# One-hots that read the row of numbers from PSUM instead of SBUF, in two edge passes of a graph network

**Trace summary.** The page is one execution under the profiler, slowest core; times in us unless marked ns, Lnnn a source line. Parts: engine busy times, 40 slices in busy tenths (PEclk is TensorE's granted clock), DMA queues, the critical chain, the costliest instruction groups (busy, mean ns, idle before and its releaser), DMA issues. The chain is left out here.

```text
span 10346.9 us, 201388 instructions
## 1 busy us (share of the span) xinstructions
PE 6014.8 (58%) x48262; PEld 4806.6 (46%) x48262; DVE 5448.8 (53%) x22952; ACT 2303.4 (22%) x7603; POOL 7517.2 (73%) x7523
## 2 busy tenths in 40 slices
PE   3444444456554545447672998998996454454444
PEld 2333333344222222236662887887885333333334
DVE  6666666655666666657771222223225444444468
ACT  3555556641000000020000002002003232232210
POOL 5777777776777777777777775775774777777766
PEclk9555555567566666668776998998996555555567
DMA  4444442213333333326662664564663333333345
GB/s 135 139 134 131 130 120 59 60 38 87 65 63 65 62 65 63 65 68 152 152 151 60 184 178 139 177 182 134 181 181 108 105 103 107 104 104 107 102 168 181
DMA packets 896620, 1192.82 MB, mean 115 GB/s; under 512 B 386144, under 2 KB 736174, under 8 KB 883502
## 3 DMA queue, kind: packets, MB, share of 16 engines
q1 hardware_dynamic: 598512, 954.90, 29.9%
q0 software_dynamic: 235520, 180.40, 9.8%
q10 hardware_dynamic: 62496, 56.50, 2.0%
HBM read 897.30 MB, written 293.84 MB: 115 GB/s over the span
## 5 line engine op out<-in xcount | busy, mean ns | idle before, releaser
L511 POOL DMA_INDIRECT gathered_p<-table_l,index_p x3136 | 3101.9, 989 | 984.1 <-issue 905.0
L578 PE MATMUL chunk_sum_p<-onehot_p,gathered_p 128*48 128x128 f32 x6272 | 1395.2, 398 | 1661.3 <-issue 1257.7
L1176 POOL DMA_INDIRECT gathered_p<-table_l,index_p x1632 | 1560.4, 956 | 653.2 <-issue 475.0
L578 PEld LDWEIGHTS chunk_sum_p<-onehot_p,gathered_p 128*48 128x48 f32 x6272 | 1062.1, 184 | 2059.0 <-issue 1513.6
L2095 POOL DMA_INDIRECT bins<-binned_p,row_index_p x1568 | 1526.5, 974 | 520.7 <-issue 462.8
L1207 PE MATMUL block_sum_p<-parts_p,counts_p 128*128 128x144 bf16 x19992 | 1325.1, 230 | 0.0
L1207 PEld LDWEIGHTS block_sum_p<-parts_p,counts_p 128*128 128x128 fp8e4 x19992 | 1287.4, 100 | 42.4 <-issue 42.4
L138 POOL DMA_INDIRECT cells<-count_p,cell_index_p x1024 | 1031.2, 1007 | 345.1 <-issue 239.7
L2113 PE MATMUL hid_ps_p<-attr_t_p,filter_w_p 80*96 80x256 f32 x784 | 425.6, 647 | 956.9 <-DMA attr_t_p<-in_ea_t 956.9
L1265 DVE TENSOR_TENSOR accT_p<-accT_p,chunk_sum_p 48x128 f32 x408 | 114.2, 280 | 1367.5 <-PE chunk_sum_p L1197 1318.6
L1010 PE MATMUL pairs_p<-window_p,turned_hot_p 128*128 128x119 f32 x3136 | 517.3, 324 | 310.6 <-DVE turned_hot_p L1068 310.5
(11 more groups left out here) (270 smaller groups left out, 10283.0 us busy)
## 6 DMA issues: line engine op xcount, KB each, us to landing
counts_p<-cells SPq DMA_DIRECT2D x408, 784.0 KB
cells<-zero_cells_row_p SPq DMA_DIRECT2D x68, 1568.0 KB
line_p<-in_dst_lines SPq DMA_DIRECT2D x392, 256.0 KB
dst_b_p<-in_dst_lines SPq DMA_DIRECT2D x98, 1024.0 KB
gathered_p<-table_l,index_p POOLq DMA_INDIRECT x4768
bins<-zero_cells_row_p SPq DMA_DIRECT2D x98, 777.0 KB
bin_p<-bins SPq DMA_DIRECT2D x98, 777.0 KB, 5.2
attr_p<-in_attr SPq DMA_DIRECT2D x98, 384.0 KB
```

Of the source, the lines that this page charges most:

```text
L511: pool.indirect_dma_start(gathered[c][:, j, :], None, table, bass.IndirectOffsetOnAxis(ap=index[c // HC][:, t:t + 1], axis=0),).then_inc(r ...
L578: mm = pe.matmul(chunk_sum[c % PB][0:F, 0:WIN], gathered[c][:, j, 0:F], onehot[c % OH][:, j, :], start=(j == 0), stop=(j == 3))
L1176: pool.indirect_dma_start(gathered[c][:, j, :], None, table_l2, bass.IndirectOffsetOnAxis(ap=index[c // HC][:, t:t + 1], axis=0),).then_in ...
```

**Timings so far.**

- median of 3 runs: 10,351.04 us (10,340.81 to 10,356.05)
- profiled execution: 10,348.7 us, span 10,346.9 us
- GpSimd (POOL) busy: 7,517.2 us, 73% of the span
- TensorE (PE) busy: 6,014.8 us, 58%
- VectorE (DVE) busy: 5,448.8 us, 53%
- ScalarE (ACT) busy: 2,303.4 us, 22%

**Computes.**

```python
def _L0_gnn_ref(node_feat, edge_feat, src, dst, eps):
    m = jax.nn.relu(node_feat[src] + edge_feat)
    neigh = jax.ops.segment_sum(m, dst, num_segments=N_NODES)
    return (1.0 + eps[0]) * node_feat + neigh
...
def _L1_gnn_ref(inputs, norm, weight1, weight2, bias1, bias2, src, dst, rel_type):
    h1 = jax.nn.relu(jnp.einsum('ni,rij->nrj', inputs, weight1) + bias1)
    h2 = jnp.einsum('nrj,rjo->nro', h1, weight2)
    msg = h2[src, rel_type] * norm
    agg = jax.ops.segment_sum(msg, dst, num_segments=inputs.shape[0])
    return jax.nn.relu(agg + bias2)
...
# layer 3 (cut): a logit per edge, and a sum by source
    adapt_logit = jnp.sum(ei * (ej @ adaptW.T), axis=-1, keepdims=True)
    agg = jax.ops.segment_sum(msg, src, num_segments=N)
```

**Modification.** In both edge passes VectorE first copies `iota`, the numbers 0..127, into a PSUM bank, and the one-hots read that copy. To free the bank in layer 1, the pair products use one bank in place of two, so the second product of a step waits until the first is copied out. Apart from that, edges that overflow their bin go to 32 groups of spare rows of `bins` in place of one.

```diff
+    IN_FLIGHT = 4 * CPS
-    bins = dram("bins", [TRASH + P, RW // 2])
+    bins = dram("bins", [TRASH + IN_FLIGHT * P, RW // 2])
...
+                numbers_made = sem(ctx, "numbers_made")
...
-                    pair_ps = [ps(ctx, f"pair_ps{k}") for k in range(2)]
+                    pair_ps = ps(ctx, "pair_ps")
+                    numbers = ps(ctx, "numbers")[:, 0:P]
...
                     histogram = ps(ctx, "histogram")
+                    numbers = ps(ctx, "numbers")[:, 0:P]
...
                                     for b in range(BPS):
-                                        pe.wait_ge(copied, s * BPS + b + 1)
-                                        pe.matmul(pair_ps[b % 2][:, 0:NZ], type_hot[:, b * P:(b + 1) * P],
+                                        pe.wait_ge(copied, s * BPS + b + 2)
+                                        pe.matmul(pair_ps[:, 0:NZ], type_hot[:, b * P:(b + 1) * P],
                                                   logits[:, :], start=True, stop=True).then_inc(found, 1)
...
                         dve.sem_inc(sum_added, PB)
+                        dve.tensor_copy(numbers, iota[:, :]).then_inc(numbers_made, 1)
+                        dve.wait_ge(numbers_made, 1)
...
-                                oh = dve.tensor_scalar(bin_hot[c % 4][:, j, :], iota[:, :],
+                                oh = dve.tensor_scalar(bin_hot[c % 4][:, j, :], numbers,
                                                        bin_of[:, bass.ds(q * 4 + j, 1)], None, ALU.is_equal)
...
-                                        oh = dve.tensor_scalar(onehot[c % OH][:, j, :], iota[:, :],
+                                        oh = dve.tensor_scalar(onehot[c % OH][:, j, :], numbers,
                                                                rel_col[:, bass.ds(t, 1)], None, ALU.is_equal)
                                     else:
-                                        oh = dve.tensor_scalar(onehot[c % OH][:, j, :], iota[:, :],
+                                        oh = dve.tensor_scalar(onehot[c % OH][:, j, :], numbers,
                                                                rel_col[:, bass.ds(t, 1)],
                                                                scale_col[:, bass.ds(t, 1)], ALU.is_equal, ALU.mult)
...
-                                        dve.tensor_scalar(cell_hi[c % 2][:, j, :], iota[:, :],
+                                        dve.tensor_scalar(cell_hi[c % 2][:, j, :], numbers,
                                                           src_hi[:, bass.ds(t, 1)], None, ALU.is_equal)
-                                        oh = dve.tensor_scalar(cell_lo[c % 2][:, j, :], iota[:, :],
+                                        oh = dve.tensor_scalar(cell_lo[c % 2][:, j, :], numbers,
                                                                src_lo[:, bass.ds(t, 1)],
                                                                other_end[:, bass.ds(t, 1)], ALU.is_equal, ALU.mult)
...
-                                    act.activation(made_rows[:, b, :], pair_ps[b % 2][:, 0:NZ],
+                                    act.activation(made_rows[:, b, :], pair_ps[:, 0:NZ],
                                                    ACT.Copy).then_inc(copied, 1)
...
+                trash = sb(ctx, "trash", [P, IN_FLIGHT])
...
+                        dve.tensor_scalar(trash[:, :], iota[:, 0:IN_FLIGHT], float(P), spare[:, 0:1], ALU.mult, ALU.add)
...
-                        dve.tensor_scalar(bin_row[:, :], place[:, :], spare[:, 0:1], None, ALU.min).then_inc(place_step, 2)
+                        dve.tensor_tensor(bin_row[:, :].rearrange("p (r k) -> p r k", k=IN_FLIGHT),
+                                          place[:, :].rearrange("p (r k) -> p r k", k=IN_FLIGHT),
+                                          trash[:, :].unsqueeze(1).broadcast_to([P, T // IN_FLIGHT, IN_FLIGHT]),
+                                          ALU.min).then_inc(place_step, 2)
```

More of the change, by code:

```diff
@@ L521, in _ @@
                             pe.wait_ge(emb_loaded, 32)
-                            pe.matmul(pair_ps[0][0:ZD, 0:NZ], adapt[:, :], emb_t[:, :], start=True, stop=True
+                            pe.matmul(pair_ps[0:ZD, 0:NZ], adapt[:, :], emb_t[:, :], start=True, stop=True
                                       ).then_inc(emb_product, 1)
                             pe.wait_ge(emb_copied, 1)
-                            pe.matmul(pair_ps[1][0:NZ, 0:NZ], emb_t[:, :], ab[:, :], start=True, stop=True
+                            pe.matmul(pair_ps[0:NZ, 0:NZ], emb_t[:, :], ab[:, :], start=True, stop=True
                                       ).then_inc(emb_product, 1)
@@ L640, in _ @@
                             dve.wait_ge(emb_product, 1)
-                            dve.tensor_copy(ab[:, :], pair_ps[0][0:ZD, 0:NZ]).then_inc(emb_copied, 1)
+                            dve.tensor_copy(ab[:, :], pair_ps[0:ZD, 0:NZ]).then_inc(emb_copied, 1)
                             dve.wait_ge(emb_product, 2)
-                            dve.tensor_copy(logits[:, :], pair_ps[1][0:NZ, 0:NZ]).then_inc(emb_copied, 1)
+                            dve.tensor_copy(logits[:, :], pair_ps[0:NZ, 0:NZ]).then_inc(emb_copied, 1)
                             dve.tensor_scalar(has_edge[:, :], degree[:, :], 0.0, None, ALU.is_gt).then_inc(cheb_step, 1)
```

**Effect.** Change in run time: -1.1%.

| | before | after |
|---|---|---|
| median | 10,347.58 us (4 runs) | 10,233.10 us (4 runs, 10,229.65 to 10,256.05) |
| ratio after / before | | 0.9891, 95% interval 0.9877 to 0.9905 |
| profiled execution, span | 10,348.7, 10,346.9 us | 10,256.05, 10,254.2 us |

The account below looks back on a forecast made before the run. The prediction took GpSimd's row gathers to bound the edge passes of layers 0 and 1. Removing 3,136 x (989 - 950) ns = 122 us, all on the path, with VectorE's added time fitting its waits, gave 10,235 us, range 10,195 to 10,300 us.

Parts of the forecast that it names:

- GpSimd sets the pace: Edge passes of layers 0 and 1: GpSimd's 3,136 row gathers, 3,101.9 us, set the pace; the engines behind mostly wait.
- The surplus over 950 ns per gather, 122 us, goes: Edge passes of layers 0 and 1: 3,136 gathers fall from 989 to 950 ns, saving 122 us, all on the path.
- VectorE pays some 0.06 us per one-hot and has room: Layer 0: twelve one-hots cost about 0.7 us more per 5.2 us chunk, against about 1.1 us of waiting; layer 1 has more room.
- the slower rival: Longer PSUM start-up adds 0.15 us per one-hot; VectorE limits layer 0 at some 5.5 us per chunk; chance of slower 0.06.
- A one-hot at the double rate holds GpSimd off: Edge passes: SBUF-to-SBUF one-hots at VectorE's faster rate hold GpSimd off SBUF; gathers take 1.02 us, against 0.94 without one-hots.
- The single pair bank lies beside the path: Layer 1: the shared pair bank makes TensorE wait for one ScalarE copy per step, beside the path.
- The spare rows cost nothing: Rows for edges that overflow their bin: no cost that the prediction could see.

**Why the prediction was right.**

The main cause: before, VectorE made its one-hots from SBUF to SBUF at the double rate, and GpSimd, whose row gathers set the pace of both passes, was held off meanwhile. At the plain rate it isn't: the gathers fell from 989 to 955 ns. ("Double" and "plain" name the two kinds of one-hot, 273 and 336 ns in layer 0.) With all one-hots put back to SBUF the kernel took 10,366.88 us; with eight of layer 0's twelve and four of layer 1's eight reading SBUF at the plain rate, and the others PSUM, it took 10,232.75 us, the same as the changed kernel (10,233.10 us, from 10,347.58 us). So for the one-hots tried, where the numbers lie doesn't count. That it is the rate, and not the form of the operation that has it, is the reading that fits; the runs changed both together.

- *GpSimd sets the pace.* Right: layers 0 and 1 became shorter by 41.4 and 64.1 us and GpSimd's busy time in them fell by 42.3 and 64.1 us, while VectorE worked 251 and 170 us more. (Each figure is from one profiled execution.)
- *The surplus over 950 ns per gather, 122 us, goes.* Right in kind, a little large. The gathers fell from 989 to 955 ns, 106.0 us in the traces; the medians of all runs differ by 114.5 us. The profiled execution was the changed kernel's slowest: in two other runs that leave layer 0 as changed, its stretch took 1,985.6 and 1,986.4 us and not 1,998.1 us. Layer 1's now average 946 ns and have no surplus left (between 2,450 and 4,350 us); layer 0's average 964 ns (between 90 and 2,060 us; 956 ns in those two runs). The long ones that remain go with the add of the edge attributes, which has two operands in SBUF: between 600 and 1,400 us all 40 gathers over 0.97 us overlap that add (up to 1.18 us), though the other 123 that overlap it don't get longer; 209 that met the count one-hots alone averaged 0.954 us. That the add holds them was not tried.
- *VectorE pays some 0.06 us per one-hot and has room.* Right: the median of layer 0's first one-hot went from 273 to 336 ns, bin_hot's from 274 to 334 ns. The wait for gathered rows in layer 0 shrank from 418.0 to 165.6 us over 1,900 us and was not used up. So VectorE did not become the limit of layer 0, and the slower rival, in which it does and the kernel takes 10,410 us, did not come.
- *A one-hot at the double rate holds GpSimd off.* Right for both kinds of layer 1, but not alike, which the prediction left open. Layer 1's bin_hot alone, put back to SBUF, gives back 66 us of its stretch and its scaled one-hots alone, those that place the edges, 17 us; the predicted sum didn't depend on the split. What the prediction did not see is that the holding goes both ways: with the scaled one-hots back, 268 of them ran over their median by 29.9 us in all, most of them until just after a gather's end, and the gathers by 17.7 us; with bin_hot back the gathers ran over by 63.0 us and bin_hot by 18.6 us.
- *The single pair bank lies beside the path.* Right for the changed kernel: TensorE's pair products waited 20.7 us in total for ScalarE's copies in layer 1, and GpSimd's gathers were at 0.95 us with issue gaps of 0.30 us throughout. Alone, in the kernel before, it made a ratio of 1.0002 (0.9993 to 1.0011).
- *The spare rows cost nothing.* Right as far as the runs show: all that follows layer 1 took 5,886.6 us before and 5,887.7 to 5,888.9 us in three runs that have the spare rows. In the profiled executions of the changed kernel and of the run with SBUF at the plain rate it took 5,898.8 and 5,899.9 us; each was the slowest of its four, by 21 and 16 us over the next.

The Trainium skill, SBUF — State Buffer, section "Who interferes with whom", says that VectorE in a two-port mode and GpSimd take a shared port pair by turns, each for a whole instruction, and that a VectorE instruction with at most one SBUF input outside those modes does not contend. The runs agree with the second part: 0.95 us under plain-rate one-hots from SBUF. On the first part they agree in that either engine can be the one that is held, the gather at 1.66 us in place of 0.94 and the one-hot until 0.05 us after a gather's end; but some gathers were held for more than one instruction, the longest by 0.72 us beside a run of four that took 0.86 us.

The Trainium skill, VectorE: DVE Perf Modes, section "Why PSUM operands drop a tier", has fp32 from PSUM run at the plain rate. The trace agrees as far as it goes: layer 0's first one-hot took 336 ns from PSUM and 273 ns from SBUF.

**What to carry to other kernels.**

Where GpSimd issues the gathers that set the pace, look at the mean of a gather against its minimum, and at which VectorE lines the long ones overlap. Here a slower VectorE operation that leaves GpSimd alone was worth more than a faster one, because VectorE still had waits to spend; a PSUM operand was the way to get it. Measure the kinds of operation one by one: the same rate did not mean the same harm, and what counts is which of the two engines is held, the one that sets the pace or the one that waits anyway.

**What the runs showed of the hardware that was not expected.**

- Two kinds of double-rate one-hots of the same size did unequal harm: layer 1's bin_hot (one scalar, bf16 out) 66 us, the scaled ones (two scalars, f32 out) 17 us, 1,568 operations each.
- VectorE is held as well: before, 227 of 1,472 scaled one-hots and 230 of 1,470 bin_hots between 2,450 and 4,350 us took more than 0.03 us over their median, up to 0.58 and 0.53 us; in the changed kernel none did.
- A gather that starts with four double-rate one-hots can be held for most of their run: 1.66 us in place of 0.94 us, beside one-hots that took 0.86 us. It need not be: of 44 that started within 0.1 us of the first of four bin_hots, 19 stayed under 0.98 us.
- The harm is not fixed by the one-hots alone, for a reason that stays open: with all of them in SBUF, the changed kernel's layer 1 took 2,041 us and the kernel before 2,013 us, at the same one-hot medians (333 and 334, 274 and 274 ns).
